# Batch attention of a decoder layer: block-diagonal message products replaced by 32x64 products, with the norm as an identity product

**Profile.** One profiled execution on the slowest core, in us unless ns is written; L12 is line 12 of the kernel. 1 busy time (PEld: TensorE's weight loads), 2 busy tenths in 40 slices (PEclk: granted clock), 3 DMA queues, 4 the chain that ended last, 5 costly groups with the idle time before them and its releaser, 6 DMA issues.

```text
span 901.6 us, 19325 instructions
## 1 busy us (share of the span) xinstructions
PE 816.7 (91%) x6749; PEld 445.9 (49%) x6749; DVE 554.3 (61%) x1027; ACT 514.6 (57%) x1012; POOL 537.2 (60%) x456
## 2 busy tenths in 40 slices
PE   6789699999999999999999996899789999999970
PEld 2664345545545546446446445345345555555530
DVE  6897567577667666765866864998732222222267
ACT  4778686586585684785785774453124444444451
POOL 6743657858859858957957968323324444444444
PEclk9799799999999999999999999999799999999985
DMA  8055515524424335335245225622345575879812
GB/s 307 3 124 184 184 55 181 164 102 153 144 116 153 126 116 172 107 134 168 93 151 160 86 97 182 282 76 90 113 138 185 185 256 188 275 275 340 293 63 98
DMA packets 51739, 142.47 MB, mean 158 GB/s; under 512 B 6368, under 2 KB 8416, under 8 KB 47328
## 3 DMA queue, kind: packets, MB, share of 16 engines
q1 hardware_dynamic: 43568, 116.93, 38.2%
q0 software_dynamic: 7520, 24.65, 7.9%
q10 hardware_dynamic: 592, 0.08, 0.1%
HBM read 97.85 MB, written 41.68 MB: 155 GB/s over the span
## 4 chain that ended last, share of the span: by engine, by line
PE 63%; DVE 13%; POOL 11%; issue 8%; ACT 3%; DMA 2%; SPq 0%; POOLq 0%; DVEq 0%; ACTq 0%
PE ps L1570 32%; POOL reg_h L619 5%; PE ps L1993 4%; PE ps L1995 4%; PE ps L1994 4%; POOL reg_h L615 4%; PE ps L1758 2%; PE ps L1972 2%; PE ps L2018 2%; PE ps L2016 2%; PE ps L2017 2%; POOL ring_mem L564 2%; PE ps L1745 2%; PE ps L1725 1%; PE ps L2003 1%
## 5 line engine op out<-in xcount | busy, mean ns | idle before, releaser
L1570 PE MATMUL ps<-wo_hi,reg_b 128*128 128x512 f16 x448 | 143.8, 382 | 8.6 <-DVE ring_mem L1192 8.6
L619 POOL TENSOR_TENSOR reg_h<-reg_h 128x512 f16<-128x512 f32 x88 | 110.0, 1260 | 37.4 <-ACT reg_h L854 32.7
L646 POOL DMA_INDIRECT y_rows<-reg_h,to_row x47 | 47.8, 1016 | 111.1 <-ACT reg_h L1028 111.1
L578 POOL TENSOR_TENSOR ring_mem<-kv,ring_mem 128x512 f16<-128x512 f32 x64 | 81.9, 1284 | 53.6 <-ACT ring_mem L788 53.6
L1570 PE MATMUL ps<-hT_hi,wq_hi 128*128 128x512 f16 x256 | 98.1, 383 | 16.7 <-DVE ring_mem L1183 16.7
L615 POOL TENSOR_SCALAR reg_h<-reg_h 128x512 f32<-128x512 f32 x56 | 92.0, 1644 | 27.9 <-ACT reg_h L852 27.9
L1570 PE MATMUL ps<-hT_lo,wq_hi 128*128 128x512 f16 x256 | 98.0, 383 | 0.0
L1570 PE MATMUL ps<-hT_hi,wq_lo 128*128 128x512 f16 x256 | 98.0, 383 | 0.0
L1570 PE MATMUL ps<-wo_lo,reg_b 128*128 128x512 f16 x224 | 85.4, 381 | 0.0
L1570 PEld LDWEIGHTS ps<-wo_hi,reg_b 128*128 128x128 f16 x448 | 44.0, 98 | 64.7 <-issue 10.2
L1993 PE MATMUL ps<-ring_mem,reg_h 128*128 x188 | 71.8, 382 | 4.4 <-DVE reg_h L1526 4.3
(11 more groups left out here) (312 smaller groups left out, 2044.6 us busy)
## 6 DMA issues: line engine op xcount, KB each, us to landing
w_split<-reg_h SPq DMA_DIRECT2D x96, 256.0 KB, 2.3
ring_mem<-w_split SPq DMA_DIRECT2D x16, 1536.0 KB, 7.4
reg_h<-in_wgu SPq DMA_DIRECT2D x64, 256.0 KB, 3.4
stage<-in_wq SPq DMA_DIRECT2D x8, 1024.0 KB, 6.7
stage<-in_wo SPq DMA_DIRECT2D x8, 1024.0 KB, 4.9
reg_h<-in_wd SPq DMA_DIRECT2D x32, 256.0 KB, 3.0
wkv_st<-in_wkv SPq DMA_DIRECT2D x8, 512.0 KB, 7.3
ring_mem<-in_x_half SPq DMA_DIRECT2D x8, 256.0 KB, 5.7
```

Of the source, the lines that this page charges most:

```text
L578: pool.tensor_tensor(sq_lo[:, j // 2, 8 * th:8 * th + 8, j % 2, :], sq32[:, u % 2, :].rearrange("p (b s) -> p b s", s=S), w, ALU.subtract) ...
L619: pool.tensor_tensor(hl[:, 1, :], st, hl[:, 0, :], ALU.subtract).then_inc(pre_split, 1)
L646: pool.indirect_dma_start(y_rows, bass.IndirectOffsetOnAxis(ap=to_row[:, r - 1:r], axis=0), y[r % 2], None).then_inc(scattered[r % 2], 16)
L1570: last = pe.matmul(dst, lhsT(c), rhs(c), start=(m == 0), stop=(m == n - 1))
```

**Old kernel.**

| | before |
|---|---|
| time, median of 3 runs | 905.45 us (903.62 to 914.51) |
| profiled execution | 903.46 us, its span 901.6 us |
| TensorE matmul busy | 816.7 us (91%) |
| TensorE weight loads busy | 445.9 us (49%) |
| VectorE busy | 554.3 us (61%) |
| ScalarE busy | 514.6 us (57%) |
| POOL busy | 537.2 us (60%) |
| chain that ended last, by engine | PE 63%, DVE 13%, POOL 11%, issue 8% |

**Reference program.**

```python
def _L0_attn_ref(x):                       # x: (16, 64, 512), already normalised
    b, c, l = x.shape
    q = jnp.transpose(x, (2, 0, 1))        # (l, n, c)
    scale = jnp.asarray(c, x.dtype) ** 0.5
    scores = jnp.einsum('lnc,lmc->lnm', q, q) / scale
    prob = jax.nn.softmax(scores, axis=-1)
    msg = jnp.einsum('lnm,lmc->lnc', prob, q)
    return x + jnp.transpose(msg, (1, 2, 0))
...
x = x + _L0_attn_ref(_layernorm(x, axis=-1))
x = x + _L0_xattn_ref(_layernorm(x, axis=-1), ctx_4096, ...)
x = x + _L0_ffn_ref(_layernorm(x, axis=-1), ...)
```

**Modification.** The message is taken by products of 32 partitions (two features of 16 rows) straight from the transposed probabilities, so the block-diagonal buffers, their clearing and their copies go. The same PSUM blocks first receive a product of qT1 with the identity, which adds the normalised rows, so POOL's addition of x and h goes too. The four Gram banks follow each other on TensorE, and the eight groups of transposes come after them. The scaling of the probabilities by their inverse sums moves from VectorE to POOL, ScalarE's conversions of the context are spread between the exponentials, and four small instructions of VectorE move behind the first normalisation.

```diff
-        p1_diag = [w.rearrange("p (j c) -> p j c", c=P) for w in (
-            x_res[:, 0:4, :].rearrange("p t d -> p (t d)"), x_res[:, 4:8, :].rearrange("p t d -> p (t d)"),
-            hT_hi[:, :, :].rearrange("p k t -> p (k t)").bitcast(F32),
-            hT_lo[:, :, :].rearrange("p k t -> p (k t)").bitcast(F32))]
...
-            for b in range(4):
-                pool.memset(p1_diag[b], 0.0).then_inc(diag_zero, 1)
-                pool.wait_ge(diag_zero, b + 1)
-
-            pool.wait_ge(h1_dve, len(DVE_ROWS))
-            pool.wait_ge(h1_act, len(ACT_ROWS))
-            for j in range(4):
-                n = slice(4 * j, 4 * j + 4)
-                pool.tensor_tensor(xh[:, n, :], xh[:, n, :], hq[:, :, n].rearrange("p l n -> p n l"),
-                                   ALU.add).then_inc(x_plus_h, 1)
-
-            for c in range(KC):
+            def context_lo(c):
                 pool.wait_ge(ctx_hi_done, c + 1)
                 pool.tensor_tensor(ctx_lo[:, c, :], ctx_st[:, c, :], ctx_hi[:, c, :],
                                    ALU.subtract).then_inc(ctx_split, 1)
+
+            def first_scale(b):
+                pool.wait_ge(sums_done, b + 1)
+                blocks = e1[:, b, :].rearrange("p (j m) -> p j m", m=32)
+                pool.tensor_tensor(blocks, blocks, sinv[:, b, :].unsqueeze(2).to_broadcast([P, 16, 32]),
+                                   ALU.mult).then_inc(probs_scaled, 1)
+
+            context_lo(0)
+            first_scale(0)
+            first_scale(1)
+            context_lo(1)
+            first_scale(2)
+            first_scale(3)
+            context_lo(2)
+            context_lo(3)
...
-            def first_diag(b):
-
-                act.wait_ge(p1_done, b + 1)
-                act.wait_ge(diag_zero, 4)
-                for k in range(4):
-                    rows = slice(32 * k, 32 * k + 32)
-                    act.activation(p1_diag[b][rows, :, rows], p1T[rows, b, :].rearrange("p (j m) -> p j m", m=32),
-                                   ACT.Copy).then_inc(diag_done, 1)
-
+            context_hi(0)
+            context_hi(1)
             first_exp(0)
+            context_hi(2)
+            context_hi(3)
             first_exp(1)
+            first_exp(2)
             for t in range(4):
                 first_qT(t)
-            first_diag(0)
-            first_exp(2)
+            first_exp(3)
             for t in range(4, 8):
                 first_qT(t)
-            first_diag(1)
-            first_exp(3)
-            first_diag(2)
-            first_diag(3)
...
+            normalise_rows(1, lambda n: hq[:, :, n], h1_dve)
+
             dve.wait_ge(numbers, 10)
             dve.memset(used[:, 0:PRE], 1.0)
             dve.tensor_copy(count16[:, :], count_up[:, :])
             dve.tensor_scalar(below[:, :], count_up[:, :], row_no[:, 0:1], None, ALU.is_gt)
             dve.tensor_tensor(before[:, :, :], count_up[:, 0:E].unsqueeze(1).to_broadcast([P, E, E]),
                               count_up[:, 0:E].unsqueeze(2).to_broadcast([P, E, E]), ALU.is_lt)
...
-            def first_probs(b):
+            def first_sums(b):
                 blocks = e1[:, b, :].rearrange("p (j m) -> p j m", m=32)
                 dve.wait_ge(e1_done, b + 1)
                 then(dve.tensor_reduce(ssum[:, b, :], blocks, AX.X, ALU.add))
-                then(dve.reciprocal(sinv[:, b, :], ssum[:, b, :]))
-                then(dve.tensor_tensor(blocks, blocks, sinv[:, b, :].unsqueeze(2).to_broadcast([P, 16, 32]), ALU.mult))
+                dve.reciprocal(sinv[:, b, :], ssum[:, b, :]).then_inc(sums_done, 1)
+
+            def first_probs(b):
+                dve.wait_ge(probs_scaled, b + 1)
                 dve.transpose(p1T[:, b, :], e1[:, b, :]).then_inc(p1_done, 1)
 
             first_shift(0)
-            for b in range(1, 4):
-                first_shift(b)
-                first_probs(b - 1)
+            first_shift(1)
+            first_sums(0)
+            first_shift(2)
+            first_sums(1)
+            first_probs(0)
+            first_shift(3)
+            first_sums(2)
+            first_probs(1)
+            first_sums(3)
+            first_probs(2)
             first_probs(3)
 
-            dve.wait_ge(x_plus_h, 4)
-            xl = xh.rearrange("p n l -> p l n")
+            xl = xh.rearrange("p n (j k l) -> p k j l n", k=4, l=2)
             for u in range(8):
                 dve.wait_ge(msg, u + 1)
-                part = xl[:, 32 * u:32 * u + 32, :]
-                dve.tensor_tensor(part, part, ps[:, (u + 4) % 8, :].rearrange("p (l n) -> p l n", n=B),
+                jh, k = u // 4, u % 4
+                part = xl[:, k, 16 * jh:16 * jh + 16, :, :]
+                dve.tensor_tensor(part, part, ps[:, (u + 4) % 8, :].rearrange("p (j l n) -> p j l n", l=2, n=B),
                                   ALU.add).then_inc(x1_done, 1)
...
-            gram_bank(0, 0)
-            gram_bank(0, 1)
+            for jh in range(2):
+                for half in range(2):
+                    gram_bank(jh, half)
             pe.wait_ge(var_ready, 1)
-            for t in range(4):
+            for t in range(8):
                 first_transposes(t)
-            gram_bank(1, 0)
-            for t in range(4, 8):
-                first_transposes(t)
-            gram_bank(1, 1)
+
+            def first_message(jh, rhs, first):
+
+                for j in range(16):
+                    for k in range(4):
+                        rows = slice(32 * k, 32 * k + 32)
+                        for half in range(2):
+                            last = pe.matmul(ps[half * S:half * S + S, 4 * (1 - jh) + k, 32 * j:32 * j + 32],
+                                             qT1[rows, 16 * jh + j, half * S:half * S + S],
+                                             rhs(rows, 2 * jh + half, j),
+                                             start=first and j == 0, stop=j == 15 and not first)
+                        if j == 15 and not first:
+                            last.then_inc(msg, 1)
 
             pe.wait_ge(qT1_done, 8)
             for jh in range(2):
-                pe.wait_ge(diag_done, 8 * jh + 8)
                 if jh == 1:
                     pe.wait_ge(s1_shift, 4)
-                for u in range(4):
-                    for half in range(2):
-                        for j in range(4 * u, 4 * u + 4):
-                            last = pe.matmul(ps[half * S:half * S + S, 4 * (1 - jh) + u, (j % 4) * P:(j % 4 + 1) * P],
-                                             qT1[:, 16 * jh + j, half * S:half * S + S],
-                                             p1_diag[2 * jh + half][:, j, :], start=True, stop=True)
-                    last.then_inc(msg, 1)
+                first_message(jh, lambda rows, b, j: ident[rows, rows], True)
+                pe.wait_ge(p1_done, 2 * jh + 2)
+                first_message(jh, lambda rows, b, j: p1T[rows, b, 32 * j:32 * j + 32], False)
```

More of the change, by code:

```diff
@@ L298, in decoder_kernel @@
         shift_ready, masks16 = sem("shift_ready"), sem("masks16")
-        h1_dve, h1_act, x_plus_h = sem("h1_dve"), sem("h1_act"), sem("x_plus_h")
+        h1_dve, h1_act = sem("h1_dve"), sem("h1_act")
         weights_scaled = sem("weights_scaled")
@@ L302, in decoder_kernel @@
         gram, s1_shift, e1_done, p1_done = sem("gram"), sem("s1_shift"), sem("e1_done"), sem("p1_done")
-        diag_zero, diag_done, h2_dve, h2_act = sem("diag_zero"), sem("diag_done"), sem("h2_dve"), sem("h2_act")
+        sums_done, probs_scaled, h2_dve, h2_act = sem("sums_done"), sem("probs_scaled"), sem("h2_dve"), sem("h2_act")
         msg, x1_done, x1_moved = sem("msg"), sem("x1_done"), sem("x1_moved")
@@ L712, in _, with context_hi @@
             act.wait_ge(ctx_in, 16)
-            for c in range(KC):
+            def context_hi(c):
                 act.activation(ctx_hi[:, c, :], ctx_st[:, c, :], ACT.Copy).then_inc(ctx_hi_done, 1)
@@ L1091, in _ @@
             joined(1, (B - 2, B - 1)).then_inc(stats1, 1)
[L1093 to L1098, removed]
             row_scales(1, 7)
@@ L1110, in _ @@
             normalise_rows(1, lambda n: hq[:, :, n], h1_dve)
+            dve.wait_ge(numbers, 10)
+            dve.memset(used[:, 0:PRE], 1.0)
+            dve.tensor_copy(count16[:, :], count_up[:, :])
+            dve.tensor_scalar(below[:, :], count_up[:, :], row_no[:, 0:1], None, ALU.is_gt)
+            dve.tensor_tensor(before[:, :, :], count_up[:, 0:E].unsqueeze(1).to_broadcast([P, E, E]),
+                              count_up[:, 0:E].unsqueeze(2).to_broadcast([P, E, E]), ALU.is_lt)
             def wq_lo_chunk(c):
```

**Effect.** The kernel now needs 1.9% more time.

The changed kernel takes 923.61 us (median of 4 runs, 922.45 to 924.17) where the kernel before takes 905.49 us in the same comparison: a ratio of 1.0188, 95% interval 1.0141 to 1.0234. It is slower by about 18 us; whether by more than 2% the interval leaves open.

The account below looks back on a forecast made before the run. VectorE and TensorE in turn bound the first 58 us; TensorE's instruction supply eats VectorE's gain: 49 + 4.09 + 3.2 + 1.3 = 57.6 us, where the statistics ended before. So 905.5 us, 901 to 911 in 8 of 10 cases.

Parts of the forecast that it names:

- What bounds the stage: First 58 us: VectorE and TensorE alternately set the end; gains or losses there reach the kernel's end almost undiminished.
- What is saved on VectorE: Before the message: two constants (0.47 + 0.41 us) and four scalings, the longest 1.67 us, leave VectorE's path.
- The constants ahead of the norm: Two small VectorE instructions ahead of the first norm, 0.47 + 0.41 us, removed from the path.
- the pace of the message: TensorE's 1,024 message records: 10 us fast, 20 us starved, 15 us assumed, halves ending near 41.5 and 49 us.
- a fast pace: TensorE's message at the rate of Gram blocks, 1.29 us for 128 records: 10 us, stage gaining 2.5 to 3 us.
- a starved one: TensorE's message at the first two Gram banks' rate, 4.96 us for 256 records, 19 ns each: 20 us.
- The start of the message: TensorE before the message: four Gram banks in a row end near 28 us, transposes and evictions near 34 us.
- The strongest way to slower: TensorE's message starves throughout, second half ends at 54 us or later, kernel about 911 us; over 2% slower: chance 0.02.

**Why the prediction was wrong.**

The prediction was 905.5 us, no change, with 901 to 911 as the range; the kernel takes 923.61 us.

The cause: the new message is 1,024 matmul records with 1,024 weight loads in one dense stream, where it was 128 and 128, and TensorE gets 256 instructions per 3.5 to 4.0 us there. Each of the seven gaps in it ended 1.31 to 1.42 us after one instruction packet of 16 KB had come in. The message took 27.9 us (38.49 to 66.4 us), 15.7 us of it busy and 12.2 us in seven gaps without instructions; the statistics behind it ended 17.2 us later than before. Put into the kernel before by itself, the message cost 15.5 us at the same place in its trace, and 13.3 us of the whole time (918.05 beside 904.76 us). With half of its records left out, the identity products, it took 12.9 us; with all of its records and half of their columns, still 26.8 us. What was not varied is the fetch itself.

- **What bounds the stage: right in kind.** The prediction said that whatever the stage loses goes on to the end. It did: 17.2 of 18.1 us. It said that TensorE would take over from VectorE, and it did, so far that VectorE's additions, which were to start well before 41.66 us, started at 50.87.
- **What is saved on VectorE: right, and most of it off the path.** The constants ahead of the norm were to save 0.47 + 0.41 us: from the end of the statistics to the shift took 15.15 - 12.09 = 3.06 us before and 14.88 - 12.72 = 2.16 us after. The scaling took 1.05 us on POOL, where about 1.2 us was expected. The probabilities of the first half were ready at 35.05 us (near 34 was said), the last at 39.37 us instead of 41.73. VectorE then stood idle for 11.5 and 8.4 us, waiting for message banks.
- **The failed step: the pace of the message.** The prediction took 10 us at a fast pace, 20 us at a starved one of 19 ns per record, and settled on 15 us in the middle. It was 27.9 / 1,024 = 27 ns per record. The starved pace came from the first two Gram banks of the kernel before, 256 records in 4.96 us with one gap of 1.78 us. That stretch had begun with instructions already there: 178 records ran before the first gap, behind 27 wide products that had taken TensorE 6 us, where in the steady state each 128 records brought a gap. A pace taken over such a stretch counts the store as if it were supply. The page of the profile before had the size of a block, 40 instruction packets of 0.66 / 40 = 0.0165 MB; that one holds 256 instructions came out only of the kernel after, with 7 packets more for 896 matmul records and as many weight loads more.
- **The start of the message, also late.** The Gram banks were to end near 28 and the transposes and evictions near 34 us. The four banks in a row hit three gaps of 1.37, 1.40 and 0.68 us and ended near 32 us; transposes and evictions took 6.5 us more, and the message started at 38.49 us.
- **The strongest way to slower, right in kind and too small.** It had the stream starve throughout and the kernel at about 911 us, from the same 19 ns. The second half was to end at 54 us or later in that case; it ended at 66.4.
- **The clock is not the cause.** The granted clock was 1.00 (2.4 GHz) over the wide products from 15.0 to 19.2 us, at the lower of its two levels, 0.50 (1.2 GHz), from 25.1 to 31.9 us, behind the first gaps of the Gram banks, at 1.00 again from 37.1 to 41.8 us, behind transposes without a gap, and at 0.50 from 41.8 to 69.1 us, behind the first gap of the message. The gaps were there at both levels. At 1.00 the first 141 records of the message took 1.63 us, 1.75 us of nothing followed, and work resumed after 3.39 us; at 0.50 the next 128 took 2.04 us, and work resumed after 3.46 us.

**What to carry to other kernels.**

A matmul of few columns (16 and 32 here) is priced by its instructions, not by its columns: in a long stream each 128 float32 matmul records with their weight loads cost about 3.7 us here, and eight times as many small products in place of full ones lost. A pace read from a short stretch after other work contains what had been fetched beforehand; count the records to the first gap, and take the distance from one gap to the next as the price. A kernel that takes work from one engine must ask what the engine that inherits it is short of, and here it was neither columns nor data.

**What the runs showed of the hardware that was not expected.**

- The supply of TensorE's instructions is slow beside its records: one packet of about 16 KB, 256 instructions, per 3.46 to 4.01 us in the dense stretch of the new message, while the other DMA queues stood nearly still (8 of the 9 packets between 38.4 and 66.4 us are these). The packet itself took 0.93 to 1.33 us of that; it started 1.03 to 1.68 us into a burst, and the next burst began 1.31 to 1.42 us after its end.
- Inside a burst, moving 16 instead of 32 columns took 1.97 us instead of 2.04 for 128 records, so a record costs 15 to 16 ns there, at a granted clock of 0.50, almost independently of its columns. At the higher clock, 141 records of the message took 1.63 us, 12 ns each, and Gram records of 32 columns 1.29 us for 128, 10 ns each. What sets these times no run shows.
